# Attention block on one core: maxima of the first two query tiles taken during the projection blocks, Wc slices moved to blocks 2 to 4

## The chip, the cores and the metric

The kernel runs on one core of a Trainium2 chip. The metric is the device time of one execution in microseconds (us). TensorE (PE) multiplies matrices and writes to PSUM banks, VectorE (DVE), ScalarE (ACT) and GpSimd (POOL) work on tiles, and SyncE (SP) issues most of the DMAs. Each engine takes its own instructions in order; semaphores join the engines.

## The reference

One transformer block on x of 2 x 2048 x 512, conditioned on a vector c for each of the two sequences. All of it is float32.

```python
c6 = silu(c) @ Wc + bc                                   # Wc: 512 x 3072
sh_msa, sc_msa, g_msa, sh_mlp, sc_mlp, g_mlp = split(c6, 6)
xm = ln(x) * (1 + sc_msa) + sh_msa
q = (xm @ Wq + bq) / 32; k = xm @ Wk + bk; v = xm @ Wv + bv   # 16 heads of 32
y = softmax(q k^T) v                                     # each head, 2048 x 2048
x = x + g_msa * (y @ Wo + bo)
xm2 = ln(x) * (1 + sc_mlp) + sh_mlp
out = x + g_mlp * (gelu(xm2 @ W1 + b1) @ W2 + b2)
```

## The kernel before

The program has three parts, each a block of instructions that all engines enter and leave together: `project`, `attend`, `feed_forward`.

**Projection.** The 4096 tokens are taken in eight blocks of 512 (k = 0 to 7 in the code; "block 1" to "block 8" here). A block has twelve products, m = 0 to 11: 0 to 7 are queries and keys of four groups of heads (even m queries, odd m keys), 8 to 11 are values. Each product is twelve matmuls of 128 x 512 (high and low parts of the operands, L464 to L466) into one of four banks. Behind product 3 PE transposes the next block (L458). ACT takes a product out of its bank (`take_qk`, L389 and L392; L411 for values), DVE splits it into high and low parts (`split_qk`, L286 a cast, L288 a subtraction) into one of four buffers `qk_out`, and SP stores that to DRAM (L186, `q_parts` and `k_parts`; L194 for values). At the head of a block DVE normalises the next one (`norm`, L257 to L268), and between product 3 and 4 it splits the next block's input (L277, L279). Four products of c with the slices of Wc (`part_rows`, L435; `part_columns`, L444; `part_wide`, L451; the results taken by `mod_columns` and `gate`, L307 to L320) stand between the products of block 8, in the banks `c_bank` and `g_bank`. Ahead of block 8's stores SP issues the last two loads of Wc and nine loads that attention opens with.

**Attention.** There are 32 iterations (2 sequences, 4 groups of four heads, 4 tiles of 512 queries). An iteration has 64 score products (L939), each followed by one of the 64 products that find the maxima of the *next* iteration (L925, into a ring of four banks, reduced by DVE at L839), 64 exponentials on ACT (L820), 16 products with V (L949), and sums on POOL. The maxima run ahead by LEAD = 12. When the 64 are reduced, DVE reduces them once more (L843), PE transposes the result (L931), DVE copies it into one row (L849), and SP loads that row under the queries (`load_row`): then the softmax's subtraction is part of the score product. Since the loop takes maxima one iteration ahead, an opening stands before it: the 64 maxima of iteration 0, its row, and the first twelve of iteration 1. The maxima read copies of their own, `km` (four slices of keys) and `qm` (two tiles of queries), the scores `ks` and `qs`. `load_stacked` (L82) fills each by three DMAs of 0.262 MB.

**The waits that the steps use.** `mm_taken` counts products taken by ACT; a split of product m waits for its own product to be taken, and for `qk_stored`, the store of the product four earlier, to land.

Of the kernel before, what the change touches and what calls it, by code (L numbers as in the profile page):

```python
# [4 lines left out]
F32 = mybir.dt.float32  # L5
# [6 lines left out]
P = 128  # L12
# [14 lines left out]


# [42 lines left out]
class Late:  # L71


    def __init__(self, nc, ctx):
        self.space = [Space(nc, ctx, f"late{n}") for n in range(3)]
        self.wo = ctx.enter_context(nc.sbuf_tensor("wo", [P, KT, H], F32))
# [9 lines left out]
def project(nc, sh, x, c, Wc, bc, Wq, bq, Wk, bk, Wv, bv, b1, bo, b2):  # L86
# [5 lines left out]
    with ExitStack() as ctx:  # L92
# [19 lines left out]
        wc = sb("wc", [P, 2, KT, H])  # L112
        bc_wide = sb("bc_wide", [P, 4, H])
        xb = sb("xb", [P, 2, TT, H])
# [15 lines left out]
        g_bank = pb("g_bank", [P, H])  # L130

# [4 lines left out]
        next_in = sem("next_in")  # L136
# [19 lines left out]
        ROWS_AT = ((0, 2), (1, 3), (2, 4), (3, 5))  # L156
        RESULT_AT = ((1, 2, 0), (2, 3, 0), (3, 4, 0), (4, 4, 1), (5, 5, 0), (6, 5, 1))
# [3 lines left out]
        def _(sp):  # L161
# [3 lines left out]
            sp.dma_start(xb[:, 0, :, :], x_blocks[0]).then_inc(x_in[0], 16)  # L165
            def load_wc(e):
                sp.dma_start(wc[:, e % 2, :, :], wc_parts[PARTS[e]]).then_inc(wc_in[e], 16)
# [5 lines left out]
            sp.dma_start(xb[:, 1, :, :], x_blocks[1]).then_inc(x_in[1], 16)  # L173
# [6 lines left out]
            def store(k, i, q, load_next):  # L180

                for m in range(N_QK):
                    dst = (sh.q_parts, sh.k_parts)[m % 2]
                    group, tok = sp.snap(k // BPB * G + m // 2), sp.snap(k % BPB * TOK)
                    sp.wait_ge(qk_split, 2 + N_QK * k + m + 1)
                    sp.dma_start(dst[bass.ds(group, 1), :, :, bass.ds(tok, TOK)].rearrange("a p s n -> p (a s) n"),  # L186
                                 qk_out[:, m % 4, :, :].bitcast(F32)).then_inc(qk_stored[m % 4], 16)
                    if m == N_QK // 2 and load_next:

                        sp.wait_ge(t_done, KT * (k + 1) + 1)  # L190
                        sp.dma_start(xb[:, q, :, :], x_blocks[k + 2]).then_inc(x_in[q], 16)
# [4 lines left out]
            for i in range(0, NBLK // 2 - 1):  # L196
                for q in range(2):
                    store(2 * i + q, i, q, True)
            store(NBLK - 2, NBLK // 2 - 1, 0, False)
            for e in (4, 5):  # L200
                sp.wait_ge(c_done, e - 1)
                load_wc(e)

            for n in range(3):
                sp.wait_ge(w_split[n], 1)
            for s in qk_stored:
                sp.wait_ge(s, 1 + 16 * BPB * N_QK // 4)
            load_stacked(sp, sh.space[0].parts, sh.q_parts, Q_PARTS, 0, 0, next_in)
            for chunk in range(2):
                load_stacked(sp, sh.space[1 + chunk].parts, sh.k_parts, K_PARTS, 0, chunk * TOK, next_in)  # L210
            store(NBLK - 1, NBLK // 2 - 1, 1, False)
            sp.wait_ge(next_in, 16 * 9)
# [6 lines left out]
        def _(pool):  # L219
# [20 lines left out]
            for k in range(1, NBLK):  # L240
                root(k)

        @block.vector
        def _(v):
# [8 lines left out]
            def norm(k, i, q):  # L253

                v.wait_ge(x_in[q], 16 * i + 16)
                for t in range(TT):
                    last = v.bn_stats(stats[:, t, :], xb[:, q, t, :])  # L257
# [9 lines left out]
                for t in range(TT):  # L267
                    last = v.tensor_scalar(xb[:, q, t, :], xb[:, q, t, :], mv[:, t, 0:1], rstd[:, t:t + 1],  # L268
# [72 lines left out]

            def body(k, i, q, has_next):
                if has_next:
                    norm(k + 1, i + q, 1 - q)
                split_qk(k, range(N_QK // 2))
                if has_next:
                    split_xm(k + 1, 1 - q)
                split_qk(k, range(N_QK // 2, N_QK))

            for i in range(0, NBLK // 2 - 1):  # L350
                for q in range(2):
                    body(2 * i + q, i, q, True)
            body(NBLK - 2, NBLK // 2 - 1, 0, True)
            for m in range(N_QK):
                split_qk(NBLK - 1, (m,))
                for at, e, b in RESULT_AT:
                    if at == m:
                        result(e, b)

        @block.scalar  # L360
        def _(act):
# [34 lines left out]
            def body(k, next_b, has_next):  # L396
                if not has_next:
                    for m in range(N_QK // 2):
                        take_qk(k, (m,))
                        for at, e in ROWS_AT:  # L400
                            if at == m:
                                take_rows(e)
                else:
                    take_qk(k, range(N_QK // 2))
                if has_next:
                    modulate(k + 1, next_b)
                take_qk(k, range(N_QK // 2, N_QK))
# [16 lines left out]
        def _(pe):  # L424
# [4 lines left out]
            def part_rows(e):  # L429
# [4 lines left out]
                for s in range(KT):  # L434
                    last = pe.matmul(c_bank[s * P // KT:(s + 1) * P // KT, :], c_silu[:, s, :], wc[:, e % 2, s, :], start=True, stop=True)  # L435
# [17 lines left out]
            def transposes(k, q):  # L453
                pe.wait_ge(xn_ready, k + 1)
                for t in range(KT):
                    pe.wait_ge(t_taken, KT * k + t + 1)
                    for s in range(TT):
                        last = pe.transpose(t_bank[t % 2][:, s * P:(s + 1) * P], xb[:, q, s, t * P:(t + 1) * P], sh.ident[:, :])  # L458
# [23 lines left out]

            def body(k, q, has_next):
                pe.wait_ge(xm_split, 2 + KT * (k + 1))
                products(k, q, range(N_QK // 2))
                if has_next:
                    transposes(k + 1, 1 - q)
                products(k, q, range(N_QK // 2, PER_BLOCK))
# [8 lines left out]
            for i in range(0, NBLK // 2 - 1):  # L497
                for q in range(2):
                    body(2 * i + q, q, True)
            body(NBLK - 2, 0, True)  # L500
            pe.wait_ge(xm_split, 2 + KT * NBLK)
            for m in range(PER_BLOCK):
                products(NBLK - 1, 1, (m,))
                for at, e in ROWS_AT:
                    if at == m:
                        part_rows(e)
                for at, e, b in RESULT_AT:
                    if at == m:
                        part_columns(e) if e < 4 else part_wide(e, b)


STACK = 3 * DH
Q_PARTS, K_PARTS = (0, 0, 1), (0, 1, 0)
N_IT = B * G * BPB
N_MAX = BPB * HPG * TT
CHUNK = TOK // P
N_SC = HPG * NKT
N_TILES = N_IT * NKT
N_BLOCKS = N_TILES // 2
N_QUADS = N_TILES // 4  # L520
QPI = NKT // 4
LAST_QUAD = N_QUADS - QPI
RING = 5
LEAD, BEFORE = 12, 3
# [7 lines left out]
class MaxRing:  # L532
# [4 lines left out]
    def __init__(self):  # L537
        uses = [("max", 0, n) for n in range(N_MAX)] + [("max", 1, n) for n in range(BEFORE)] + [("row", 0)]
        uses += [("max", 1, n) for n in range(BEFORE, LEAD)]
# [21 lines left out]
def attend(nc, sh, late, x, Wo, W1):  # L561
# [7 lines left out]
    with ExitStack() as ctx:  # L569
# [9 lines left out]
        km_space, qm_space = [*sh.space[1:3], *late.space[0:2]], [sh.space[0], late.space[2]]  # L579
        km = [t.parts for t in km_space]  # L580
        ks = sb("ks", [STACK + 1, HPG, S], F32R)
        qm = [t.parts for t in qm_space]
        qs = [sb(f"qs{u}", [STACK + 1, HPG, TOK], F32R) for u in range(2)]
# [5 lines left out]
        part_max = sb("part_max", [P, 2, HPG * TT, BPB])  # L589
        neg_max = sb("neg_max", [P, HPG * TT])  # L590
        neg_max_row = sb("neg_max_row", [HPG * TT, P], F32R)
# [44 lines left out]
        def _(sp):  # L636
# [3 lines left out]
            def load_ks(group, c):  # L640
                load_stacked(sp, ks[:, :, c * TOK:(c + 1) * TOK], sh.k_parts, K_PARTS, group, c * TOK, ks_in[c])
# [17 lines left out]
            def iteration(i):  # L659
                group, qt = i // BPB, i % BPB  # L660
                more_groups = group + 1 < B * G
                if i + 2 < N_IT:
                    sp.wait_ge(m_done, ring.count["max", i, N_MAX - 1])
# [31 lines left out]
            load_row(0)  # L695
# [15 lines left out]
        def _(pool):  # L711
            for s in (km_in[0], km_in[1], qm_in[0]):
                pool.sem_inc(s, 16 * 3)  # L713
            pool.memset(ks[STACK:STACK + 1, :, :].bitcast(F32), 1.0).then_inc(ones_row, 1)
# [120 lines left out]
        def _(v):  # L835
# [44 lines left out]
            for n in range(N_MAX):  # L880
                maximum(0, n)
            negative(0)
            for n in range(BEFORE):
                maximum(1, n)
            as_row(0)
            for n in range(BEFORE, LEAD):
                maximum(1, n)
# [24 lines left out]
        def _(pe):  # L912
# [15 lines left out]
            def max_transpose(i):  # L928
                pe.wait_ge(neg_ready, i + 1)
# [3 lines left out]
            def scores(i, t, h):  # L933
                if h == 0 and t % CHUNK == 0:
                    pe.wait_ge(ks_in[t // CHUNK], 16 * 3 * (i // BPB + 1))
# [3 lines left out]
                pe.matmul(s_bank[n % 3][:, :], ks[:, h, t * P:(t + 1) * P], qs[i % 2][:, h, :], start=True, stop=True).then_inc(s_done, 1)  # L939
# [49 lines left out]
            for n in range(N_MAX):  # L989
                max_product(0, n)  # L990
            for n in range(BEFORE):
                max_product(1, n)
            max_transpose(0)
            for n in range(BEFORE, LEAD):
                max_product(1, n)
            pe.wait_ge(ones_row, 1)
# [19 lines left out]
def feed_forward(nc, sh, late, x, W2, out):  # L1016
# [4 lines left out]
    with ExitStack() as ctx:  # L1021
# [16 lines left out]
        xb = [late.space[2].plain, sb("xb2", [P, TT, H])]  # L1038
# [7 lines left out]
        gated = sb("gated", [P, TT, H])  # L1046
# [362 lines left out]
def program(nc, x, cond, Wc, bc, Wq, bq, Wk, bk, Wv, bv, Wo, bo, W1, b1, W2, b2, out):  # L1409
    with ExitStack() as ctx:  # L1410
        sh = Shared(nc, ctx)
        project(nc, sh, x, cond, Wc, bc, Wq, bq, Wk, bk, Wv, bv, b1, bo, b2)
        late = Late(nc, ctx)
        attend(nc, sh, late, x, Wo, W1)
# [21 lines left out]
```

## Time and profile before

| | us |
|---|---|
| median of 3 runs (2947.97 to 2952.46) | 2948.42 |
| the profiled execution | 2950.05 |
| its span, first to last instruction | 2948.2 |
| PE busy | 2863.9 (97%) |
| DVE busy | 2033.7 (69%) |
| POOL busy | 1998.3 (68%) |
| ACT busy | 1339.6 (45%) |

A busy share is an average over parts with different limits, so the stretches are to be read one by one. The projection's products run from 27.75 to 334 us, attention's opening from 338 to 382 us, its loop to about 2058 us, and the rest is the feed-forward part. "PEclk" is the granted TensorE clock as a share of 2.4 GHz; 0.50 is 1.2 GHz.

### The profile page before, as it was taken

Reading aid. Unit: us, or ns where it says so; the run is one execution under the profiler, and the core shown is the slowest. Engines: PE = TensorE matmul, PEld = TensorE weight load, DVE = VectorE, ACT = ScalarE, POOL = GpSimd, SP = SyncE. Lnnn points to the kernel's source line nnn. Section 1 sums busy time; section 2 is a strip of 40 time slices with the busy share of each in tenths; the row PEclk is TensorE's granted clock in tenths of the full one; section 3 lists DMA queues with packets and bytes.
Section 4 is the critical chain, followed back from the end, with each engine's and each line's share of the span. In section 5 each row is a group of like instructions: output and inputs, shape, how many; then the busy total and the mean of one; then the engine's idle time right before and its main releaser. Section 6 shows DMA issues by size and latency. Waiting matters only on the chain. (4 is left out here: it accounts for less than half of the span.)

```text
span 2948.2 us, 40747 instructions
## 1 busy us (share of the span) xinstructions
PE 2863.9 (97%) x14713; PEld 1815.9 (62%) x14713; DVE 2033.7 (69%) x3384; ACT 1339.6 (45%) x2535; POOL 1998.3 (68%) x1012
## 2 busy tenths in 40 slices
PE   7999999999999999999999999998699999999998
PEld 5777555555555555555555555552587777777777
DVE  5444587777777777777777777773757757766764
ACT  2222156666666666666666666665111111111111
POOL 1000079999999999999999999996554545545453
PEclk9999789999999999999999999999799999999999
DMA  6444832422414314323324324202201101100000
GB/s 229 171 172 164 212 69 57 97 66 66 110 43 99 90 34 106 79 61 90 72 65 97 81 52 98 69 24 97 104 1 44 43 1 44 43 21 23 29 15 15
DMA packets 152766, 225.19 MB, mean 76 GB/s; under 512 B 31804, under 2 KB 48760, under 8 KB 152568
## 3 DMA queue, kind: packets, MB, share of 16 engines
q1 hardware_dynamic: 123036, 204.81, 25.6%
q10 hardware_dynamic: 29532, 17.79, 2.1%
q8 instruction: 118, 1.93, 0.3%
q14 instruction: 80, 0.66, 0.1%
HBM read 162.30 MB, written 58.97 MB: 75 GB/s over the span
## 5 line engine op out<-in xcount | busy, mean ns | idle before, releaser
L839 DVE TENSOR_REDUCE part_max<-m_bank 128x1 f32<-128x512 f32 x2048 | 1252.1, 679 | 395.0 <-PE m_bank L925 394.9
L820 ACT ACTIVATE probs<-s_bank 128x512 f32<-128x512 f32 x2048 | 1035.3, 626 | 241.7 <-PE s_bank L939 237.6
L939 PE MATMUL s_bank<-qs,ks 97*128 97x512 f32 x2048 | 847.0, 415 | 2.5 <-ACT probs L820 2.2
L722 POOL TENSOR_TENSOR low_sum<-probs 128x1024 f32<-128x1024 f32 x248 | 589.2, 2387 | 121.4 <-ACT probs L820 121.2
L737 POOL TENSOR_TENSOR high_sum<-high_sum,probs 128x1024 f32<-128x1024 f32 x256 | 608.4, 2376 | 42.5 <-ACT probs L820 5.7
L939 PEld LDWEIGHTS s_bank<-qs,ks 97*128 97x128 f32 x2048 | 385.9, 189 | 342.1 <-issue 211.2
L949 PE MATMUL y_bank<-probs,vs 128*32 128x512 f32 x4096 | 497.3, 603 | 0.0
L1315 ACT ACTIVATE h<-up_bank,vecs 128x512 f32<-128x512 f32 x128 | 88.2, 689 | 634.9 <-PE up_bank L1340 634.9
L730 POOL TENSOR_TENSOR high_sum<-probs 128x1024 f32<-128x1024 f32 x128 | 308.0, 2406 | 13.0 <-ACT probs L820 13.0
L949 PEld LDWEIGHTS y_bank<-probs,vs 128*32 128x32 f32 x4096 | 107.5, 109 | 243.7 <-issue 133.6
L1139 POOL TENSOR_TENSOR w_lo<-space_plain,w_hi 128x512 fp32r<-128x512 f32 x64 | 87.3, 1365 | 206.1 <-DVE w_hi L1224 206.1
L768 ACT ACTIVATE d_raw<-m_bank 128x512 f32<-128x512 f32 x124 | 74.2, 598 | 321.3 <-PE m_bank L955 321.3
L1338 PE MATMUL up_bank<-xm_hi,w_hi 128*128 128x512 f32 x512 | 209.6, 409 | 9.0 <-DVE xm_lo L1220 7.3
L925 PE MATMUL m_bank<-space_parts 96*128 96x512 f32 x512 | 209.5, 421 | 4.6 <-POOLq L713 3.3
L925 PE MATMUL m_bank<-late_parts,space_parts 96*128 96x512 f32 x512 | 209.0, 420 | 0.0
L925 PE MATMUL m_bank<-space_parts,late_parts 96*128 96x512 f32 x512 | 207.5, 409 | 1.5 <-DVE part_max L839 0.2
L1338 PE MATMUL acc_bank<-w_hi,h_hi 128*128 128x512 f32 x512 | 202.9, 396 | 4.3 <-DVE h_lo L1236 3.7
L1340 PE MATMUL up_bank<-xm_hi,w_lo 128*128 128x512 f32 x512 | 203.9, 398 | 0.0
L1339 PE MATMUL up_bank<-xm_lo,w_hi 128*128 128x512 f32 x512 | 203.7, 398 | 0.0
L1339 PE MATMUL acc_bank<-w_lo,h_hi 128*128 128x512 f32 x512 | 202.4, 395 | 0.0
L925 PE MATMUL m_bank<-late_parts 96*128 96x512 f32 x512 | 202.3, 395 | 0.0
L1340 PE MATMUL acc_bank<-w_hi,h_lo 128*128 128x512 f32 x512 | 202.2, 395 | 0.0
(141 smaller groups left out, 3797.4 us busy)
## 6 DMA issues: line engine op xcount, KB each, us to landing
qs<-q_parts SPq DMA_DIRECT2D x96, 256.0 KB, 5.6
ks<-k_parts SPq DMA_DIRECT2D x96, 256.0 KB, 5.1
q_parts<-qk_out SPq DMA_DIRECT2D x32, 512.0 KB, 3.4
k_parts<-qk_out SPq DMA_DIRECT2D x32, 512.0 KB, 3.4
xb<-in_x SPq DMA_DIRECT2D x12, 1024.0 KB, 7.5
space_parts<-q_parts SPq DMA_DIRECT2D x48, 256.0 KB, 4.9
space_parts<-k_parts SPq DMA_DIRECT2D x48, 256.0 KB, 4.6
late_parts<-k_parts SPq DMA_DIRECT2D x48, 256.0 KB, 4.5
```

The lines of the kernel that those rows point to most:

```text
L722: pool.tensor_tensor(low_sum[:, (2 * c + half) % 4, :, :], probs[:, first % RING, hs, :], probs[:, (first + 1) % RING, hs, :], ALU.add).th ...
L730: pool.tensor_tensor(high_sum[:, c % 2, :, :], probs[:, 4 * c % RING, hs, :], probs[:, (4 * c + 1) % RING, hs, :], ALU.add).then_inc(high_ ...
L737: pool.tensor_tensor(high_sum[:, c % 2, :, :], high_sum[:, c % 2, :, :], probs[:, (4 * c + r) % RING, hs, :], ALU.add).then_inc(high_step, 1)
L820: act.activation(probs[:, tile % RING, h, :], s_bank[(HPG * tile + h) % 3][:, :], ACT.Exp).then_inc(p_done, 1)
L839: v.tensor_reduce(part_max[:, i % 2, hs, c:c + 1], m_bank[ring.bank["max", i, n]][:, :], AX.X, ALU.max).then_inc(m_taken, 1)
L925: pe.matmul(m_bank[ring.bank["max", i, n]][:, :], qm[i % 2][0:STACK, h, s * P:(s + 1) * P], km[c][0:STACK, h, :], start=True, stop=True).t ...
L939: pe.matmul(s_bank[n % 3][:, :], ks[:, h, t * P:(t + 1) * P], qs[i % 2][:, h, :], start=True, stop=True).then_inc(s_done, 1)
L949: last = pe.matmul(y_bank[h * DH:(h + 1) * DH, :], vs[:, t, h * DH:(h + 1) * DH], probs[:, tile % RING, h, :], start=(t == 0), stop=(t == ...
L1315: act.activation(h[:, j % 2, :], up_bank[j % 2][:, :], ACT.Gelu, bias=sh.vecs[:, ROW_B1 + j:ROW_B1 + j + 1]).then_inc(up_taken, 1)
L1338: pe.matmul(bank, hi_l, hi_r, start=first, stop=False)
L1339: pe.matmul(bank, hi_l, lo_r, start=False, stop=False)
L1340: return pe.matmul(bank, lo_l, hi_r, start=False, stop=last)
```

## The change

All buffers that attention opens with are now laid ahead of the projection, in memory that the projection uses too: `Late` has five spaces instead of three. Wc slices and the first x tiles live where `km`, `qm`, `qs[0]` and `ks[0]` come later. The Wc slices' products move from block 8 to blocks 2, 3 and 4, so that `c_bank` and `g_bank` are free from block 5 on. In blocks 5 to 8 PE takes, behind certain products, two or three of 77 "early" instructions: 64 products for the maxima of iteration 0, twelve of iteration 1, and the transposition that makes the row. They use `c_bank` and `g_bank` in turn; one waits until DVE has taken the one before last. DVE takes those that stand behind product m after it has split product m + 1, up to product 7; those behind 7 to 11 it takes at the end of the block. After block 4's stores SP issues 18 loads for them (all of `km`, both `qm`); ahead of block 8's stores it issues six (`qs[0]`, `ks[0]`), and behind block 8's last store of queries and keys the row. `attend` opens with its scores, and loads the other three slices of keys, all of V and Wo beside them. `ks` is now four tensors, and the score product waits for each slice's row of ones.

The core of the diff:

```diff
+        ROWS_AT = {(1, 0): 2, (1, 4): 3, (2, 0): 4, (3, 0): 5}
+        RESULT_AT = {(1, 2): (2, 0), (1, 6): (3, 0), (2, 2): (4, 0), (2, 5): (4, 1), (3, 2): (5, 0), (3, 5): (5, 1)}
+        EARLY = [(0, n) for n in range(N_MAX)] + [(1, 0), (1, 1), "row"] + [(1, n) for n in range(2, LEAD)]
+        EARLY_ROW = EARLY.index("row")
+        early_at, at = {}, 0
+        for k in range(BPB, NBLK):
+            counts = (0, 0, 0, 0, 2, 2, 2, 2, 2, 2, 3, 3) if k < NBLK - 1 else (2, 2, 2, 2, 2, 0, 2, 1, 2, 2, 3, 3)
+            for m, count in enumerate(counts):
+                early_at[k, m] = range(at, at + count)
+                at += count
...
+            for k in range(NBLK - 1):
+                if k in (1, 2):
+                    sp.wait_ge(c_done, k + 2)
+                    load_wc(k + 3)
+                store(k, k // 2, k % 2, k < NBLK - 2)
+                if k == BPB - 1:
...
+                    load_early(qm[0], sh.q_parts, Q_PARTS, 0, qm_early[0])
+                    for chunk in range(BPB):
...
+                        load_early(km[chunk], sh.k_parts, K_PARTS, chunk, km_early[chunk])
+                    sp.wait_ge(g_taken, LAST_RESULT)
+                    load_early(qm[1], sh.q_parts, Q_PARTS, 1, qm_early[1])
+            sp.wait_ge(t_done, KT * NBLK)
+            load_early(qs0, sh.q_parts, Q_PARTS, 0, next_in)
+            load_early(ks0, sh.k_parts, K_PARTS, 0, next_in)
             store(NBLK - 1, NBLK // 2 - 1, 1, False)
...
+            def early(n):
+                v.wait_ge(em_done, n + 1)
...
+                    v.tensor_reduce(late.part_max[:, i, hs, c:c + 1], m_bank[n % 2][:, :], AX.X, ALU.max).then_inc(em_taken, 1)
...
+            def behind(k, m):
+                split_qk(k, (m,))
+                if (k, m) in RESULT_AT:
+                    result(*RESULT_AT[k, m])
+                for n in early_at.get((k, m - 1), ()):
+                    early(n)
...
+                for m in range(N_QK // 2, N_QK):
+                    behind(k, m)
+                for m in range(N_QK - 1, PER_BLOCK):
+                    for n in early_at.get((k, m), ()):
+                        early(n)
...
+            def early(n):
+                if n < 2:
+                    pe.wait_ge(g_taken, LAST_RESULT)
+                else:
+                    pe.wait_ge(em_taken, n - 1)
...
+                pe.matmul(m_bank[n % 2][:, :], qm[i][0:STACK, h, s * P:(s + 1) * P], km[c][0:STACK, h, :],
+                          start=True, stop=True).then_inc(em_done, 1)
...
+                for m in range(PER_BLOCK):
+                    products(k, q, (m,))
...
+                    for n in early_at.get((k, m), ()):
+                        early(n)
...
-            for c in (2, 3):
-                load_km(0, c)
-            load_qm(1)
-            load_qs(0)
-            for c in range(BPB):
+            load_v(0, 0)
+            for c in range(1, BPB):
                 load_ks(0, c)
                 load_v(0, c)
...
-            for n in range(N_MAX):
-                max_product(0, n)
-            for n in range(BEFORE):
-                max_product(1, n)
-            max_transpose(0)
-            for n in range(BEFORE, LEAD):
-                max_product(1, n)
```

DVE in block 5, from the last split of the next block's input (`xm_lo`) over products 4 to 7 to the next normalisation. Before:

```order
L279 TENSOR_TENSOR xm_lo<-xm,xm_hi 128x512
L286 CAST qk_out<-qk 128x512
L288 TENSOR_TENSOR qk_out<-qk,qk_out 128x512
L286 CAST qk_out<-qk 128x512
L288 TENSOR_TENSOR qk_out<-qk,qk_out 128x512
L286 CAST qk_out<-qk 128x512
L288 TENSOR_TENSOR qk_out<-qk,qk_out 128x512
L286 CAST qk_out<-qk 128x512
L288 TENSOR_TENSOR qk_out<-qk,qk_out 128x512
L257 BN_STATS stats<-xb 128x6 x4
```

The same place now, up to the cast for product 7; L353 and L355 are the cast and the subtraction of a split, L416 the reduction of an early product.

```order
L346 TENSOR_TENSOR xm_lo<-xm,xm_hi 128x512
L353 CAST qk_out<-qk 128x512
L355 TENSOR_TENSOR qk_out<-qk,qk_out 128x512
L353 CAST qk_out<-qk 128x512
L355 TENSOR_TENSOR qk_out<-qk,qk_out 128x512
L416 TENSOR_REDUCE part_max<-c_bank 128x1
L416 TENSOR_REDUCE part_max<-g_bank 128x1
L353 CAST qk_out<-qk 128x512
L355 TENSOR_TENSOR qk_out<-qk,qk_out 128x512
L416 TENSOR_REDUCE part_max<-c_bank 128x1
L416 TENSOR_REDUCE part_max<-g_bank 128x1
L353 CAST qk_out<-qk 128x512
```

The pair of reductions that belongs to the early products behind product 4 stands behind the split of product 5, and so on.

PE in block 5 where product 4 ends and product 5 begins. Before:

```order
L465 MATMUL mm_bank<-xm_lo,w_hi 128x512
L466 MATMUL mm_bank<-xm_hi,w_lo 128x512
L464 MATMUL mm_bank<-xm_hi,w_hi 128x512
L465 MATMUL mm_bank<-xm_lo,w_hi 128x512
L466 MATMUL mm_bank<-xm_hi,w_lo 128x512
```

And now, L543 to L545 being the matmuls of a product and L577 an early one:

```order
L544 MATMUL mm_bank<-xm_lo,w_hi 128x512
L545 MATMUL mm_bank<-xm_hi,w_lo 128x512
L577 MATMUL c_bank<-space_parts 128x512
L577 MATMUL g_bank<-space_parts 128x512
L543 MATMUL mm_bank<-xm_hi,w_hi 128x512
```

Two early products have come between two products of the block.

SP's queue at the end of block 4 and the start of block 5. Before:

```order
L186 DMA q_parts<-qk_out 256x1x512
L186 DMA k_parts<-qk_out 256x1x512
L194 DMA v_rows<-v_out 128x512 x4
L186 DMA q_parts<-qk_out 256x1x512
L186 DMA k_parts<-qk_out 256x1x512
```

And now:

```order
L237 DMA q_parts<-qk_out 256x1x512
L237 DMA k_parts<-qk_out 256x1x512
L249 DMA v_rows<-v_out 128x512 x4
L112 DMA space_parts<-q_parts 32x4x512 x3
L112 DMA space_parts<-k_parts 32x4x512 x6
L112 DMA late_parts<-k_parts 32x4x512 x6
L112 DMA late_parts<-q_parts 32x4x512 x3
L237 DMA q_parts<-qk_out 256x1x512
L237 DMA k_parts<-qk_out 256x1x512
```

Eighteen loads stand between block 4's last V store and block 5's first store.

## Rows read from the trace of the kernel before

**Rows 1.** Stretch: length, PE, PEld, DVE, ACT, POOL busy (instructions), PEclk, DMA share, GB/s.

```profile
184.00:220.00 36.00, 35.41 (x161) 28.38 (x160) 17.92 (x37) 10.81 (x16) 1.01 (x1) 1.00 0.50 175
...
338.00:382.00 44.00, 43.73 (x77) 20.99 (x76) 43.72 (x75) 0.81 (x1) 6.69 (x1) 0.50 0.92 198
...
434.00:486.00 52.00, 51.90 (x304) 27.47 (x304) 39.30 (x68) 34.30 (x69) 48.35 (x22) 1.00 0.16 39
```

**Rows 2.** Timeline, opening: start us, us, engine, line, operation [idle before].

```profile
337.72 8.05 PE L925 MATMUL m_bank<-space_parts 96*128 96x512 f32 x15 [3.33 <-POOLq L713]
...
342.45 34.15 DVE L839 TENSOR_REDUCE part_max<-m_bank 128x1 f32<-128x512 f32 x57
...
382.47 0.63 PE L939 MATMUL s_bank<-qs,ks 97*128 97x512 f32 x1
```

**Rows 3.** Timeline of PE in block 8, first product to last.

```profile
287.60 0.40 PE L464 MATMUL mm_bank<-xm_hi,w_hi 128*128 128x512 f32 x1
...
315.65 1.10 PE L451 MATMUL g_bank<-c_part,select_wide 128*128 128x512 f32 x2 [2.84 <-DVE gates L320]
...
334.00 0.40 PE L466 MATMUL mm_bank<-w_hi,xm_lo 128*128 128x512 f32 x1
```

**Rows 4.** Timeline of block 5: products 0 to 3 and the split behind.

```profile
178.50 0.40 PE L464 MATMUL mm_bank<-xm_hi,w_hi 128*128 128x512 f32 x1
...
189.46 0.39 PE L466 MATMUL mm_bank<-xm_hi,w_lo 128*128 128x512 f32 x1
...
189.89 0.69 ACT L392 ACTIVATE qk<-mm_bank,vecs 128x512 f32<-128x512 f32 x1 [2.11 <-PE mm_bank L466]
...
190.61 0.43 DVE L286 CAST qk_out<-qk 128x512 fp32r<-128x512 f32 x1 [1.64 <-ACT qk L392]
191.07 0.69 DVE L288 TENSOR_TENSOR qk_out<-qk,qk_out 128x512 fp32r<-128x512 f32 x1
191.68 0.42 DVE L277 CAST xm_hi<-xm 128x512 fp32r<-128x512 f32 x1
...
196.19 0.43 DVE L286 CAST qk_out<-qk 128x512 fp32r<-128x512 f32 x1 [0.17 <-ACT qk L389]
```

**Rows 5.** Timeline: a reduction and PE's weight load behind it; weights not loaded ahead.

```profile
338.25 7.26 DVE L839 TENSOR_REDUCE part_max<-m_bank 128x1 f32<-128x512 f32 x12 [13.15 <-PE m_bank L925]
339.00 0.29 PEld L925 LDWEIGHTS m_bank<-space_parts 96*128 96x128 f32 x1 [0.46 <-DVE part_max L839]
...
390.45 0.50 PE L925 MATMUL m_bank<-space_parts,late_parts 96*128 96x512 f32 x1
390.80 0.40 PE L939 MATMUL s_bank<-qs,ks 97*128 97x512 f32 x1
```

**Rows 6.** Timeline and one stretch: stores, loads and who waited for them.

```profile
207.29 8.72 SPq L194 DMA_DIRECT2D v_rows<-v_out  x4
...
214.86 0.40 PE L464 MATMUL mm_bank<-xm_hi,w_hi 128*128 128x512 f32 x1
...
300.82 0.52 SPq L186 DMA_DIRECT2D q_parts<-qk_out  x1
...
313.02 0.43 DVE L286 CAST qk_out<-qk 128x512 fp32r<-128x512 f32 x1 [5.14 <-DMA q_parts<-qk_out]
...
352.00:362.00 10.00, 10.00 (x18) 4.88 (x17) 10.00 (x18) 0.00 (x0) 0.00 (x0) 0.50 1.07 216
```

**Rows 7.** A rest of PE in block 1, and stretches that show the clock.

```profile
44.41 1.79 PE L458 MATMUL t_bank<-ident,xb 128*128 128x128 f32 x8 [2.48 <-ACT xm L378]
...
44.00:46.00 2.00, 1.59 (x9) 1.34 (x10) 1.93 (x4) 1.03 (x2) 0.00 (x0) 0.70 1.01 378
46.00:48.00 2.00, 2.00 (x6) 1.61 (x6) 1.93 (x5) 1.53 (x2) 0.00 (x0) 0.50 1.02 383
48.00:50.00 2.00, 2.00 (x9) 1.58 (x9) 1.25 (x3) 0.03 (x2) 0.00 (x0) 0.94 0.37 137
...
312.00:322.00 10.00, 7.16 (x28) 4.89 (x27) 6.49 (x11) 1.37 (x2) 0.00 (x0) 1.00 0.69 268
```

More of the change, by code:

```diff
@@ L26 @@
 MT = MLP // P
+STACK = 3 * DH
+Q_PARTS, K_PARTS = (0, 0, 1), (0, 1, 0)
+N_IT = B * G * BPB
+N_MAX = BPB * HPG * TT
+CHUNK = TOK // P
+N_SC = HPG * NKT
+N_TILES = N_IT * NKT
+N_BLOCKS = N_TILES // 2
+N_QUADS = N_TILES // 4
+QPI = NKT // 4
+LAST_QUAD = N_QUADS - QPI
+RING = 5
+LEAD, BEFORE = 12, 3
 ROW_BC, ROW_BQ, ROW_BK, ROW_BV, ROW_B1, ROW_C = 0, 6 * KT, 7 * KT, 8 * KT, 9 * KT, 9 * KT + MT
@@ L74, in __init__, with sb, maxima_spaces @@
     def __init__(self, nc, ctx):
-        self.space = [Space(nc, ctx, f"late{n}") for n in range(3)]
-        self.wo = ctx.enter_context(nc.sbuf_tensor("wo", [P, KT, H], F32))
+        def sb(name, shape, dt=F32):
+            return ctx.enter_context(nc.sbuf_tensor(name, shape, dt))
+        self.space = [Space(nc, ctx, f"late{n}") for n in range(5)]
+        self.wo = sb("wo", [P, KT, H])
+        self.part_max = sb("part_max", [P, 2, HPG * TT, BPB])
+        self.neg_max = sb("neg_max", [P, HPG * TT])
+        self.neg_max_row = sb("neg_max_row", [HPG * TT, P], F32R)
+def maxima_spaces(sh, late):
+    return [*sh.space[1:3], *late.space[0:2]], [sh.space[0], late.space[2]]
 def load_stacked(sp, dst, src, parts, group, tok, done):
@@ L130, in project @@
         g_bank = pb("g_bank", [P, H])
+        m_bank = [c_bank, g_bank]
         rows_in, w_in, wide_in = sem("rows_in"), [sem(f"w_in{n}") for n in range(3)], sem("wide_in")
@@ L396, in body @@
             def body(k, next_b, has_next):
[L397 to L407, printed above, removed]
+                for m in range(N_QK):
+                    take_qk(k, (m,))
+                    if (k, m) in ROWS_AT:
+                        take_rows(ROWS_AT[k, m])
+                    if has_next and m == N_QK // 2 - 1:
+                        modulate(k + 1, next_b)
                 for t in range(TT):
@@ L434, in part_rows @@
                 for s in range(KT):
-                    last = pe.matmul(c_bank[s * P // KT:(s + 1) * P // KT, :], c_silu[:, s, :], wc[:, e % 2, s, :], start=True, stop=True)
+                    last = pe.matmul(c_bank[s * P // KT:(s + 1) * P // KT, :], c_silu[:, s, :], wc[e % 2][:, s, :], start=True, stop=True)
                 last.then_inc(c_done, 1)
@@ L496, in _ @@
             transposes(0, 0)
[L497 to L524, printed above, removed]
+            for k in range(NBLK):
+                body(k, k % 2, k < NBLK - 1)
 def due_quad(b):
@@ L537, in __init__ @@
     def __init__(self):
-        uses = [("max", 0, n) for n in range(N_MAX)] + [("max", 1, n) for n in range(BEFORE)] + [("row", 0)]
-        uses += [("max", 1, n) for n in range(BEFORE, LEAD)]
+        uses = []
         for i in range(N_IT):
@@ L577, in sem @@
             return ctx.enter_context(nc.semaphore(name))
[L579 to L583, printed above, removed]
+        km_space, qm_space = maxima_spaces(sh, late)
+        km, qm = [t.parts for t in km_space], [t.parts for t in qm_space]
+        ks = [late.space[4].parts] + [sb(f"ks{c}", [STACK + 1, HPG, TOK], F32R) for c in range(1, BPB)]
+        qs = [late.space[3].parts, sb("qs1", [STACK + 1, HPG, TOK], F32R)]
         vs = sb("vs", [P, NKT, P])
@@ L711, in _ @@
         def _(pool):
[L712 removed]
+            for s in (*km_in, *qm_in, qs_in[0], ks_in[0]):
                 pool.sem_inc(s, 16 * 3)
[L714 removed]
+            pool.sem_inc(row_in[0], 16)
+            for c in range(1, BPB):
+                pool.memset(ks[c][STACK:STACK + 1, :, :].bitcast(F32), 1.0).then_inc(ones_row, 1)
+            pool.wait_ge(ones_row, BPB - 1)
             def low(c, half):
@@ L1045, in feed_forward @@
         h_hi, h_lo = sb("h_hi", [P, 2, TOK], F32R), sb("h_lo", [P, 2, TOK], F32R)
-        gated = sb("gated", [P, TT, H])
+        gated = late.space[4].plain
         acc_bank = [pb(f"acc_bank{t}", [P, H]) for t in range(TT)]
```

143 lines of the change are left out of this document (78 added, 65 removed).

## The prediction

> **What bounds the kernel now.** I read the stretches of the span first, then the timeline of the places that the diff touches. TensorE (PE) is the bound nearly everywhere. In the projection a block lasts 36.36 us (178.50 to 214.86) and PE is busy for 35.41 of 36.00 us at full clock, while VectorE (DVE) has 17.92 us of work; in attention's loop PE is busy for 51.90 of 52.00 us [rows 1, 4, 6]. One place is different: from 338 to 382 us, where the maxima of iteration 0 and twelve of iteration 1 are taken, DVE is busy for 43.72 of 44.00 us and PE, at a granted clock of 0.50, only waits for it, one product per 0.60 us [rows 1, 2]. That opening, from PE's first product at 337.72 to its first scores at 382.47, is 44.75 us long [rows 2]. So moving its 76 products under the projection must pay wherever PE can swallow them at its own pace, 0.233 us each (47 steps from 178.50 to 189.46 take 10.96 us [rows 4]). The question is whether it can. DVE has the time; the order in which it does the work decides.
>
> **The change part by part.**
>
> *A. The opening goes: -44.8 us.* Attention starts with its scores. What it still loads there (a slice of V, then three slices of keys, with V between) comes before it is wanted: the second slice of keys is wanted after four of an iteration's 16 tiles, about 13 us (434 to 486 us hold 69 instructions of ACT, little more than the 64 exponentials of one iteration, so one takes some 52 us [rows 1]), and stands behind 1 MB of loads, 5 us at 216 GB/s [rows 6]. POOL's three memsets and ACT's table load start with the block as before; I put them at nothing, and at 1 us if the first exponentials wait.
>
> *B. The Wc slices leave block 8: -2.8 us.* Block 8 runs from 287.60 to 334.23 (334.00 and one step), 46.6 us, against 12 products of 2.80 us, 33.6 us [rows 3, 4]. Of the 13.0 us more, 2.84 are PE's wait for the gates of a split that waited for a store [rows 3, 6]; the other 10.2 us are the slices' own matmuls, their changes of weights and results, and come back in blocks 2 to 4, where PE is as full. Only the wait is saved. The two loads of Wc that now stand ahead of the stores of blocks 2 and 3 are 1 MB each, 5 us at that rate, and a store has four products' time (11 us) before its buffer is wanted again: nothing.
>
> *C. 77 instructions on PE: +17.2 us.* 76 products and one transposition by 0.233 us are 17.9 us; the last three (0.7 us) lie behind block 8's last product, beside its V stores.
>
> *D. The gate: +44.4 us.* This is the term that decides. A pair of maxima behind product m writes two banks. The next pair, behind product m+1, has to wait on PE until DVE has reduced the last pair; but DVE's order has that reduction *behind the split of product m+1*, which waits for ACT, which waits for that very product to end. So PE, having finished product m+1, stands still while the whole chain runs. Its length is in the rows of block 5 [rows 4]: product 3's last matmul starts at 189.46, its slot ends at 189.69; ACT starts at 189.89, the cast at 190.61, the subtraction at 191.07, and DVE's next instruction at 191.68, 1.99 us behind the slot's end. There the first reduction now stands: 0.68 us, and PE loads weights 0.07 us after one ends (338.25 and 0.68, 339.00 [rows 5]). That is 2.74 us until the pair's first product can start. The second reduction ends 0.60 us later. The pair's second product starts then, with weights that could not be loaded ahead, 0.35 us instead of 0.23 (390.45 to 390.80 [rows 5]): 3.69 us in all, of which 0.47 stand in C. I take 3.2 us for each gated place. How many: in blocks 5 to 7 pairs stand behind products 4 to 9. Product 4's is free (the pair ahead is a block old), 5, 6 and 7 are gated, 8 and 9 are not, since DVE has no splits left. In block 8 products 1 to 4 are gated, 6 is not (no pair behind 5), and the row's transposition behind 7 is. So 9 + 4 places by 3.2 us, and one by 2.8 us: 44.4 us. Nothing hides them: in such a place PE has no other instruction to go on with.
>
> *E. The triples: +5.6 us.* Behind products 10 and 11 stand three, and the third waits for the first's reduction: about 0.40 us to the first's end [rows 4], 0.68 and 0.07 us, 1.15 us from the first's start, where PE would be ready after 0.47; with the weights' 0.1 us that is 0.8 us, seven times (the eighth lies beside the V stores).
>
> *F. Eighteen loads ahead of block 5's stores: +8 us.* They are issued behind the last V store of block 4, about 1.2 us into the next block (216.0 against 214.86 [rows 6]). 18 x 0.262 MB are 4.7 MB, 22 us at 216 GB/s, and the first store of block 5 (0.52 MB) lands behind them some 26 us into the block. The split of product 4 needs that buffer, and stood 17.7 us into the block (196.19 against 178.50 [rows 4]). The nearest case is block 8 of before: a store issued at 300.82 behind nine such loads and two of Wc let its split go at 313.02, after DVE had stood idle for 5.14 us [rows 6]. Here the wait is about 8.5 us at product 4 and moves into the gate of product 5. I take 8 us, 3 if the loads run a quarter faster than that row, 11 if the next stores queue as well.
>
> *G. The clock: +12 us.* In a gated place PE now rests for 2.7 us between two stretches of matmuls. The rows show both outcomes. After 2.48 us of rest behind transpositions the granted clock was 0.70, 0.50 and 0.94 in the next three pieces of 2 us, 3.4 us at half clock in all, which costs half of it, 1.7 us, where PE has work [rows 7]. After 2.84 us in block 8 it stayed at 1.00 [rows 3, 7]. And in the opening, with a product every 0.60 us, it stayed at half throughout [rows 1, 2]. My places lie between: the long rest of F surely falls, of the other thirteen I count about half: 8 dips by 1.5 us. The bounds are 0 and, with 14 dips of 1.7 us, 24 us; with the whole of every gated place's next product at 1.2 GHz (half of 2.4 GHz, so another 2.3 us each, at 14 places) 33 us.
> The Trainium skill, "TensorE: Matmul & The Clock Gate", section "A second HAM failure mode: psum-queue depth-cycling", describes a kernel whose engine makes short pauses between groups of matmuls because it cycles through PSUM banks, and whose clock swings between the two levels for it. By that rule nearly every gated place here would pay; the trace before has one pause of this length that paid and one that didn't.
>
> *Sum.* -44.8 - 2.8 + 17.2 + 44.4 + 5.6 + 8 + 12 = +39.6 us. The profiled execution took 2950.05 us (its span is 2948.2), 1.6 us over the median of 2948.42; so 2989.7 for such an execution, and **2988 us** as a median.
>
> **The rivals.**
> *The clock holds.* If 2.7 us of rest is borne everywhere, as the rest in block 8 was, G falls to nothing: 2976 us. For it: that row. Against: the other two.
> *The clock is low wherever PE is gated.* Then G is 33 us: 3009 us. For it: in the opening half a stream of matmuls did not bring the clock back. Against: between two gates stand 2.8 us of dense matmuls, and behind product 8 the stream is dense again.
> *The gate doesn't bite, and the kernel is faster.* If the reductions of a pair ran as soon as the pair is done, under the next product, D and G would vanish and F would be at most the 3 us that a late store costs by itself: -44.8 - 2.8 + 17.2 + 5.6 + 3 = -22, 2926 us. It decides at one point: whether a pair's reductions stand ahead of or behind the next split on DVE. For it: DVE is idle for half of each block [rows 1]. Against: the order of DVE's instructions in the diff, where the cast and subtraction of the next product come first, and DVE takes its instructions in that order.
> *The opening comes back.* If attention's first scores waited for keys because the 13 loads crowd each other, up to the 20 us that all of them take less the 13 us of four tiles: 7 us more, 2995 us. Against: the order of the loads.
>
> **How the numbers follow.** The forecast, with some dips of the clock, 0.60; the clock holds, 0.18; the clock is low at every gate, 0.10; the opening partly comes back, 0.05; the gate doesn't bite, 0.07. The fixed terms A to E give +19.6 us; with F at 3 and G at nothing the time is 2971, with F at 11 and G at 24 it is 3003; a gate that is shorter than its chain by a tenth takes 4 us off the lower end. The range is 2967 to 3003, and leaves out the last case and half of the third, some 0.15. Faster by over 0.2% (6 us, about what can be told from no change) only where the gate doesn't bite, 0.06; within it 0.02, if the gate bites at half its length and nothing else comes; slower 0.92.
>
> **What would show it.** In the timeline of PE in blocks 5 to 7: behind products 5, 6 and 7 an idle time of some 2.7 us before the first of two products into c_bank and g_bank, released by DVE's reductions, and none behind 4, 8 and 9; in block 8 the same behind 1 to 4 and 7. Blocks 6 and 7 about 52 us long at full clock (36.4 + 4.2 + 9.6 + 1.6), block 5 longer by F, blocks 2 to 4 longer by some 10 us together. The first such idle time in block 5 some 8 us longer than the rest, with DVE waiting for a store of q_parts. The granted clock under 1.00 in some windows of blocks 5 to 8. Attention's first scores some 3 us behind the projection's end, and its loop unchanged. I am wrong if blocks 5 to 7 stay near 41 us, or if PE's idle time there is put down to loads rather than to part_max.

## The result, and the profile after

The changed kernel takes 2998.92 us (median of 4 runs, 2997.66 to 2999.93); the kernel before, on the same chip, 2949.73 us (4 runs). The ratio is 1.0166, 95% interval 1.0148 to 1.0183: slower by 49 us, inside the predicted range, 11 us above the predicted time. The profiled execution took 2997.66 us, its span is 2995.5, 47.3 more than before.

| part | before | after | difference |
|---|---|---|---|
| blocks 2, 3, 4 | 36.37 each | 40.52, 39.27, 39.27 | +9.95 |
| block 5 | 36.37 | 63.17 | +26.80 |
| block 6 | 36.37 | 55.90 | +19.53 |
| block 7 | 36.37 | 54.60 | +18.23 |
| block 8 | 46.63 | 62.04 | +15.41 |
| projection's end to first scores | 48.24 | 4.01 | -44.23 |
| attention from its first scores | 1692.1 | 1692.1 | 0 |
| feed-forward products, first start to last | 865.4 | 867.0 | +1.6 |

(A block is measured from its first product to the next block's first.) The opening is gone, and the four blocks that took it in are 80 us longer.

The stretches of blocks 5 to 8 of the changed kernel, and one of attention's loop; columns as in [rows 1]:

```profile
188.00:251.00 63.00, 46.35 (x180) 34.99 (x178) 22.98 (x40) 11.40 (x17) 0.00 (x0) 0.86 0.64 175
252.00:307.00 55.00, 45.59 (x177) 34.16 (x175) 28.34 (x54) 10.80 (x16) 1.01 (x1) 0.91 0.32 113
308.00:362.00 54.00, 44.40 (x177) 33.47 (x176) 30.07 (x55) 10.70 (x16) 2.81 (x2) 0.94 0.25 95
362.00:424.00 62.00, 48.25 (x165) 35.55 (x165) 22.12 (x39) 7.29 (x11) 0.00 (x0) 0.86 0.35 110
...
482.00:534.00 52.00, 51.89 (x305) 27.48 (x303) 39.25 (x68) 34.29 (x69) 48.04 (x22) 1.00 0.17 42
```

Against [rows 1]: PE, busy for 35.41 of 36.00 us before, now rests for 9 to 17 us in each block, while DVE is busy for 36 to 56% of the time and POOL for almost none. No engine is full. That is the mark of a chain through several engines. The granted clock, 1.00 before, is 0.86 to 0.94. The loop's row is as it was.

The timeline of the changed kernel at block 5's first gate, at a gate of block 6 and at attention's start:

```profile
208.67 0.69 ACT L476 ACTIVATE qk<-mm_bank,vecs 128x512 f32<-128x512 f32 x1 [2.58 <-PE mm_bank L545]
215.59 0.43 DVE L353 CAST qk_out<-qk 128x512 fp32r<-128x512 f32 x1 [9.62 <-DMA q_parts<-qk_out]
...
218.65 0.79 PE L577 MATMUL c_bank<-space_parts 96*128 96x512 f32 x1 [10.01 <-DVE part_max L416]
...
268.63 0.40 PE L577 MATMUL g_bank<-space_parts 96*128 96x512 f32 x1
...
271.44 0.40 PE L545 MATMUL mm_bank<-xm_hi,w_lo 128*128 128x512 f32 x1
271.88 0.69 ACT L476 ACTIVATE qk<-mm_bank,vecs 128x512 f32<-128x512 f32 x1 [2.58 <-PE mm_bank L545]
272.60 0.43 DVE L353 CAST qk_out<-qk 128x512 fp32r<-128x512 f32 x1 [2.12 <-ACT qk L476]
273.06 0.69 DVE L355 TENSOR_TENSOR qk_out<-qk,qk_out 128x512 fp32r<-128x512 f32 x1
273.67 0.68 DVE L416 TENSOR_REDUCE part_max<-c_bank 128x1 f32<-128x512 f32 x1
...
274.26 0.68 DVE L416 TENSOR_REDUCE part_max<-g_bank 128x1 f32<-128x512 f32 x1
...
274.40 0.50 PE L577 MATMUL c_bank<-space_parts 96*128 96x512 f32 x1 [2.57 <-DVE part_max L416]
...
275.00 0.50 PE L577 MATMUL g_bank<-space_parts 96*128 96x512 f32 x1
275.34 0.40 PE L543 MATMUL mm_bank<-xm_hi,w_hi 128*128 128x512 f32 x1
...
428.18 0.77 PE L1008 MATMUL s_bank<-late_parts 97*128 97x512 f32 x1 [2.33 <-POOLq L785]
```

The middle is the predicted chain, link by link. The product's last matmul starts at 271.44 and its slot ends at 271.67. ACT takes the product, DVE casts and subtracts, and only then reduces the pair that stands in `c_bank` and `g_bank`, which it could have read since 269.0 (268.63 and 0.40): DVE stood idle for 2.12 us ahead of that cast with both banks full. PE starts again at 274.40, 2.73 us behind the slot's end; the next product starts at 275.34, 3.67 us behind it.

Three of the groups of waits in 150 to 420 us of the changed kernel; columns: engine, what it wanted, who released it, us in total, times, longest:

```profile
PEld c_bank L577 <- DVE part_max L416: 49.8, 17, 10.5
...
DVE part_max L416 <- PE c_bank L577: 22.8, 10, 4.7
...
DVE qk_out L353 <- DMA q_parts<-qk_out: 9.6, 1, 9.6
```

PE waits for DVE's reductions, and DVE waits for PE: each for the other. The store is late once.

### The profile page after: what moved, and what is told of

Same layout as the page of the kernel before. It is cut to its first block and busy times, and to the rows that moved or that the text cites. A ratio compares the mean times of both kernels' runs of the same rounds, so it can differ in the third digit from the quotient of the medians.

```text
span 2995.5 us, 40758 instructions
## 1 busy us (share of the span) xinstructions
PE 2865.9 (96%) x14713; PEld 1823.4 (61%) x14713; DVE 2038.0 (68%) x3384; ACT 1339.6 (45%) x2535; POOL 1999.8 (67%) x1015
## 5 line engine op out<-in xcount | busy, mean ns | idle before, releaser
L913 DVE TENSOR_REDUCE part_max<-m_bank 128x1 f32<-128x512 f32 x1972 | 1207.7, 681 | 385.8 <-PE m_bank L991 385.8
L1008 PE MATMUL s_bank<-late_parts,ks 97*128 97x512 f32 x768 | 319.2, 416 | 0.2 <-ACT probs L894 0.2
L1008 PE MATMUL s_bank<-qs,ks 97*128 97x512 f32 x768 | 317.9, 417 | 1.5 <-ACT probs L894 1.4
L804 POOL TENSOR_TENSOR high_sum<-probs 128x1024 f32<-128x1024 f32 x128 | 308.1, 2407 | 10.9 <-ACT probs L894 10.6
L1008 PEld LDWEIGHTS s_bank<-qs,ks 97*128 97x128 f32 x768 | 144.6, 189 | 133.1 <-issue 79.6
L1008 PEld LDWEIGHTS s_bank<-late_parts,ks 97*128 97x128 f32 x768 | 144.6, 188 | 122.5 <-issue 80.5
L300 POOL TENSOR_TENSOR rstd<-var_eps,neg_half 128x4 f32<-128x4 f32 x8 | 8.1, 1011 | 292.2 <-DVE var_eps L332 292.2
```

Source lines behind the costliest of these rows:

```text
L804: pool.tensor_tensor(high_sum[:, c % 2, :, :], probs[:, 4 * c % RING, hs, :], probs[:, (4 * c + 1) % RING, hs, :], ALU.add).then_inc(high_ ...
L913: v.tensor_reduce(part_max[:, i % 2, hs, c:c + 1], m_bank[ring.bank["max", i, n]][:, :], AX.X, ALU.max).then_inc(m_taken, 1)
L1008: pe.matmul(s_bank[n % 3][:, :], ks[c][0:STACK + 1, h, s * P:(s + 1) * P], qs[i % 2][0:STACK + 1, h, :], start=True, stop=True).then_inc(s ...
```

## The experiments

Four theories of the parts were on trial: the order on DVE (term D of the sum), the eighteen loads (F), the clock (G), the triples (E). Runs 1 to 3 each change one of them in the changed kernel, run 4 joins the first two, and run 5 takes the triples out of run 4. The kernel before took 2949.73 us beside the changed kernel, 2951.02 beside runs 1 to 4 and 2951.09 beside run 5 and the repetition of run 4, so a difference between runs that were not made side by side is good to 1 or 2 us.

**1. Reductions ahead of the split.**

```diff
             def behind(k, m):
+                for n in early_at.get((k, m - 1), ()):
+                    early(n)
                 split_qk(k, (m,))
                 if (k, m) in RESULT_AT:
                     result(*RESULT_AT[k, m])
-                for n in early_at.get((k, m - 1), ()):
-                    early(n)
```

> Only DVE's order is changed: the reductions of the pair behind product m - 1 stand ahead of the split of product m. Theory (the gate: PE waits in 14 places because the reduction stands behind the split of the product that has just ended): the rests of 2.73 us behind products 5, 6, 7 and behind 1 to 4 and 7 of block 8 vanish (44 us), and with them the clock's dips in blocks 6 to 8 (about 15 us); the wait for the eighteen loads in block 5 stays. About 2940 us, 0.980 of the changed kernel. Rival 1 (DVE has too little time in these blocks, whatever its order): 2985 to 2999 us, PE still waits for part_max. Rival 2 (the loads and their share of the memory slow the blocks): 2990 to 2999 us, with waits put down to stores or loads.

Measured: 2937.62 us (2937.34 to 2940.79), 0.9958 of before (0.9941 to 0.9974). Blocks 5 to 8 take 53.45, 42.16, 43.48 and 38.90 us. Two lines exchanged for two, no instruction more or less, are worth 61 us. Its timeline in block 6:

```profile
261.82 0.69 DVE L355 TENSOR_TENSOR qk_out<-qk,qk_out 128x512 fp32r<-128x512 f32 x1
...
262.43 0.68 DVE L416 TENSOR_REDUCE part_max<-c_bank 128x1 f32<-128x512 f32 x1
...
263.03 0.68 DVE L416 TENSOR_REDUCE part_max<-g_bank 128x1 f32<-128x512 f32 x1
...
263.70 0.40 PE L577 MATMUL c_bank<-space_parts 96*128 96x512 f32 x1
...
263.93 0.39 PE L577 MATMUL g_bank<-space_parts 96*128 96x512 f32 x1
...
264.62 0.43 DVE L353 CAST qk_out<-qk 128x512 fp32r<-128x512 f32 x1 [0.91 <-ACT qk L473]
```

The reductions now stand in time in which DVE waited for ACT, and the pair follows its product on PE without a rest, 0.23 us an instruction. Its stretches:

```profile
188.00:241.00 53.00, 42.18 (x178) 32.76 (x177) 23.99 (x42) 10.79 (x16) 0.00 (x0) 0.90 0.79 212
242.00:283.00 41.00, 39.31 (x174) 30.97 (x174) 27.90 (x54) 10.80 (x16) 1.01 (x1) 1.00 0.43 151
```

With the rests gone the clock is 1.00 but in block 5. There the loads remain: behind product 5 PE rests for 9.30 us, while DVE waits for the store.

```profile
214.48 0.43 DVE L353 CAST qk_out<-qk 128x512 fp32r<-128x512 f32 x1 [9.98 <-DMA q_parts<-qk_out]
...
216.29 0.80 PE L577 MATMUL c_bank<-space_parts 96*128 96x512 f32 x1 [9.13 <-DVE part_max L416]
```

**2. The loads spread.** `qm[0]` and the first slice of keys stay behind block 4; the second slice goes ahead of block 5's V stores, the third behind block 5, the fourth and `qm[1]` behind block 6.

```diff
-                    for chunk in range(BPB):
...
+                    load_chunk(0)
+                if k == BPB:
+                    load_chunk(2)
+                if k == BPB + 1:
+                    load_chunk(3)
                     sp.wait_ge(g_taken, LAST_RESULT)
```

> Only SP's order is changed: of the eighteen loads behind block 4, six stay there, three come ahead of block 5's V stores, three behind block 5, six behind block 6. Theory: the long rest of PE in block 5 (10.2 us behind product 5) shrinks to the 2.73 us of the other gated places, 7.5 us, and the clock's first fall, 10 us at half, becomes a shorter one or none, 2 to 4 us; block 5 falls from 63.2 to about 53 us, the rest is as it is: 2988 to 2990 us. Rival (the loads are the main cost): 2960 us or less. Rival (the clock and the gates take what the loads give back): 2997 us.

Measured: 2989.27 us (2986.13 to 2991.75), 1.0129 of before (1.0113 to 1.0144), 9.7 less than with the loads in a row. Its timeline at block 5's first gate, and beneath it the stretch of that block:

```profile
209.39 0.43 DVE L361 CAST qk_out<-qk 128x512 fp32r<-128x512 f32 x1 [2.11 <-ACT qk L484]
...
211.19 0.50 PE L585 MATMUL c_bank<-space_parts 96*128 96x512 f32 x1 [2.57 <-DVE part_max L424]
```
```profile
188.00:245.00 57.00, 47.95 (x180) 35.92 (x178) 22.81 (x40) 11.23 (x17) 0.00 (x0) 0.88 0.51 152
```

The long rest has become one like the others, so the store behind the loads was its cause. But the block is 57.43 us long where some 53 were expected: the clock is nearly as low as it was, 0.88 against 0.86, and where the fall of the clock used to lie mostly inside the long rest, it now lies on work. The time is the expected one, but not its working, so the hit is in part luck: block 5 was to give 10 us and gave 5.7, and blocks 5 to 8 together gave 6.9 in the profiled execution.

**3. The rests filled.** In every gated place nine matmuls stand ahead of the pair, into a bank that no one reads then; their result is not used.

```diff
+                    if (k, m) in GATED:
+                        pe.wait_ge(t_taken, 2 + KT * min(k + 2, NBLK))
+                        for _ in range(9):
+                            pe.matmul(t_bank[0][:, :], w_hi[:, 0, 0, 0:P], xm_hi[:, q, 0, :], start=True, stop=True)
```

> In each of the 14 gated places PE does nine matmuls of no use (into a transposition's bank that is free there) ahead of the early product that waits: about 2.1 us of the 2.73 us that it rests otherwise. Order, waits and loads are those of the changed kernel. Theory (the rests lower the clock, and that costs 18 us beside the rests themselves): the granted clock stays at 1.00 in blocks 6 to 8, products there take 2.57 us from first to last matmul start, and the time falls by 10 to 16 us, to 2983 to 2989 us, though PE does 126 matmuls more; the fall behind the long rest in block 5 stays. Rival (the dips cost next to nothing, since PE waits anyway): 2999 us or a few more.

Measured: 2982.25 us (2976.77 to 2984.39), 1.0103 of before (1.0087 to 1.0118), 16.7 less than without them, just over the 10 to 16 expected; the profiled executions differ by 13.3. Its timeline at the gate of block 6, and the stretches of blocks 5 to 8:

```profile
271.46 2.26 PE L594 MATMUL t_bank<-xm_hi,w_hi 128*128 128x512 f32 x9
...
273.45 0.68 DVE L416 TENSOR_REDUCE part_max<-c_bank 128x1 f32<-128x512 f32 x1
...
274.19 0.49 PE L577 MATMUL c_bank<-space_parts 96*128 96x512 f32 x1 [0.47 <-DVE part_max L416]
```
```profile
188.00:251.00 63.00, 51.16 (x208) 38.92 (x206) 23.16 (x41) 11.39 (x17) 0.00 (x0) 0.92 0.66 176
252.00:302.00 50.00, 47.15 (x203) 36.02 (x201) 27.50 (x53) 10.33 (x16) 1.01 (x1) 1.00 0.35 123
303.00:354.00 51.00, 48.15 (x205) 36.63 (x205) 29.93 (x55) 10.48 (x16) 2.81 (x2) 1.00 0.27 103
355.00:409.00 54.00, 50.62 (x207) 37.89 (x206) 21.91 (x39) 7.30 (x11) 0.00 (x0) 1.00 0.40 127
```

The gate is as long as it was (the pair starts 2.73 us behind its product's slot), PE does more work, and the kernel is faster: what these 126 matmuls give back is the clock alone. It is 1.00 in blocks 6 to 8, and falls once in block 5, behind the long rest, which nine matmuls don't fill. Blocks 6 and 7 take 51.74 us, block 8 54.92, together 14.1 us less than in the changed kernel; block 5, with its fall, takes 62.83, 0.3 less.

**4. Both causes taken away:** the edits of 1 and 2 together, measured twice, the second time beside run 5.

> DVE's order of e1 and SP's of e2 together. Theory: gates, dips and the wait for loads are all gone; what the early work still costs is PE's own 17 us and the triples' 5.6 us, against 44.8 us of the opening: some 24 us under the kernel before, about 2926 us. Rival (DVE's time): no better than 2980 us.

> The joined run (reductions of a pair ahead of the next split, eighteen loads spread over blocks 5 to 8) once more, beside the run without triples on the same chip: 2925 to 2931 us, blocks 5 to 8 of 42.2, 42.2, 43.4 and 38.9 us, one short rest near 0.8 us behind product 5 of block 7, where a memset of 2048 columns on GpSimd stands beside a split on DVE that takes 2 us in place of 0.42.

Measured: 2927.84 us (2925.34 to 2931.41) and 2927.74 us (2926.51 to 2929.66), 0.9922 (0.9907 to 0.9937) and 0.9921 (0.9907 to 0.9934) of before. It is 71 us under the changed kernel and 23 under the one before. The stretches of blocks 5 and 6 and, beneath, the timeline in block 7 (of the first of the two runs):

```profile
187.00:229.00 42.00, 40.31 (x179) 31.80 (x178) 23.33 (x41) 11.39 (x17) 0.00 (x0) 1.00 0.69 207
229.00:271.00 42.00, 40.30 (x179) 31.74 (x179) 28.91 (x56) 10.79 (x16) 1.01 (x1) 1.00 0.51 169
```
```profile
284.52 0.42 DVE L352 CAST xm_hi<-xm 128x512 fp32r<-128x512 f32 x1
...
285.52 1.80 POOL L316 MEMSET late_parts<- 1x2048 f32 x1 [9.11 <-PE t_bank L545]
...
285.58 2.03 DVE L352 CAST xm_hi<-xm 128x512 fp32r<-128x512 f32 x1
...
288.26 0.42 DVE L352 CAST xm_hi<-xm 128x512 fp32r<-128x512 f32 x1
```

Blocks 5 and 6 take 42.17 and 42.16 us, 5.8 more than before: 18 instructions by 0.233 us and two triples by 0.8. In block 7 one rest of 0.84 us is left, behind product 5. DVE is late there by the 1.6 us that a cast lost beside a memset on POOL.

**5. No triples:** the joined run, with a pair behind product 3 in place of the third instruction behind products 10 and 11.

```diff
-            counts = (0, 0, 0, 0, 2, 2, 2, 2, 2, 2, 3, 3) if k < NBLK - 1 else (2, 2, 2, 2, 2, 0, 2, 1, 2, 2, 3, 3)
+            counts = (0, 0, 0, 2, 2, 2, 2, 2, 2, 2, 2, 2) if k < NBLK - 1 else (2, 2, 2, 2, 2, 1, 2, 2, 2, 2, 2, 2)
```

> The order and the loads as in the run that joins the two (reductions of a pair ahead of the next split, eighteen loads spread), and in addition no triple: in blocks 5 to 7 two early transpositions stand behind each of products 3 to 11, in block 8 two behind every product but the sixth, which has one. Theory (a third transposition is not covered by the products beside it and costs 0.8 us in each of seven places, with nothing else hidden behind it): 7 x 0.8 = 5.7 us less than the joined run beside it, some 2922 us, blocks 5 and 6 near 40.6 us each, no rest and no fall of the clock in blocks 5 to 8 but at their boundaries. Rival (a pair behind product 3 stands too early: its pieces of q, or DVE's reductions beside the first splits of the block, come late): a rest of 1 to 3 us behind product 3 in each block takes the gain back, 2925 to 2931 us. Rival (the triple's time goes to the next pair's wait): same as the joined run within 2 us.

Measured: 2928.41 us (2925.11 to 2929.68), no different from the joined run beside it: the first rival's time, and its mechanism in part. (The early "transpositions" of the expectation are the early products.) Its timeline in block 5:

```profile
202.68 0.39 PE L585 MATMUL g_bank<-space_parts 96*128 96x512 f32 x1
...
205.32 0.69 DVE L354 TENSOR_TENSOR xm_lo<-xm,xm_hi 128x512 fp32r<-128x512 f32 x1
...
205.93 0.68 DVE L424 TENSOR_REDUCE part_max<-c_bank 128x1 f32<-128x512 f32 x1
...
206.67 0.49 PE L585 MATMUL c_bank<-space_parts 96*128 96x512 f32 x1 [0.80 <-DVE part_max L424]
```

The triples' time is gone, but the pair behind product 3 is written while DVE splits the next block's input; its reductions come 3.0 us later, and the pair behind product 4 waits for them, 0.96 us and more weights not loaded ahead. So the rest stands behind product 4, not 3; in block 7, where the slowed cast stands ahead of those reductions, it is 2.56 us. Block 5 takes 41.94 us against 42.25 in the joined run beside it, block 8 is 0.6 us shorter, and blocks 5 to 8 together are 1.0 us shorter. Attention then starts 5.3 us behind the last instruction on PE, where the joined run has 2.3, and that takes the gain back and more. SP waits there for the last V store to land, 3.4 us against 1.5 in the joined run; the store took 3.9 us against 2.0. Why it was late in this execution stays open. So the triples' price is read from the traces, and no run shows their 5.7 us as a gain in time.

## Why the prediction was right, and where it was off

The forecast case came, with all its steps. By terms, in us (the profiled executions):

| term | predicted | measured | from |
|---|---|---|---|
| A, the opening | -44.8 | -44.2 | 48.24 to 4.01 |
| B, Wc out of block 8 | -2.8 | -3.1 | -13.03 there, +9.95 in blocks 2 to 4 |
| C, 77 instructions | +17.2 | +17.2 | 0.23 us each in run 1 |
| D, the gate | +44.4 | +44.2 | 13 places of 3.66 to 3.67 us at full clock, slot's end to next product, 0.47 of it in C; one of 2.84, 0.23 in C |
| E, triples | +5.6 | +5.7 | 1.51 against 0.70, seven times |
| F, loads ahead of stores | +8 | +7.5 | the first rest is 10.18 us, 2.73 of it in D |
| G, the clock | +12 | +18.4 | what is left of the projection's 89.9 |
| feed-forward | 0 | +1.6 | may be scatter |

*A, B and E* held within 0.6 us. Attention opened 4.0 us behind the projection, with none of the crowding that the fourth rival needed, and its loop didn't change.

*D* was read from one place of the trace before [rows 4, 5] and came out within 0.02 us a place (2.74 and 3.69 predicted, 2.73 and 3.67 measured): a chain of instructions on engines that do nothing else in that time is as long as its rows say. The rests stand behind products 5, 6 and 7 of blocks 5 to 7, and 1 to 4 and 7 of block 8, and none behind 4, 8 and 9. Run 1 shows the cause: with the order alone exchanged they go.

*F* held as well, by the row of block 8 [rows 6]. DVE waited 9.62 us for the store. What did not hold is its price in the rival where the gate doesn't bite: I put a late store at 3 us there, and run 1 shows a rest of 9.30 us behind product 5 and a fall of the clock behind it. A split that waits for its store holds up the reductions queued behind it on DVE, in whichever order they come. Between runs 1 and 4 the loads are worth 9.8 us, 11.3 of block 5. So that rival's 2926 us needed both edits, and with both of them 2927.8 was measured.

*G* is the mis-sized term: 18.4 us, where 12 were put, inside its bounds of 0 to 24. I counted 8 dips by 1.5 us. The trace of after has ten falls of the clock in blocks 5 to 8, at 1.8 us each, so both the count and the price were too low. Six last 3.4 us, as long as the one they were sized by [rows 7], three 6.8 and one 10.2, together 51 us at half clock (the shares of the four stretches above give the same: 0.14 x 63, 0.09 x 55, 0.06 x 54 and 0.14 x 62, doubled). They cost 18 and not 26 us because in 8.1 us of that time PE had no matmul, 6.6 of them in the long rest, and because the second product of a pair starts some 0.60 us behind the first at either clock (218.65 and 219.24, 274.40 and 275.00), as it waits for DVE. What made three falls twice as long stays open: one (280.3 to 287.1) has the next gate's rest in it, but the other two (232.5 to 239.3 and 392.9 to 399.7) stand behind the last gate of a series, with PE at work. Run 3 tests the term by itself: with the rests filled, blocks 6 to 8 are 14.1 us shorter at a clock of 1.00, and blocks 6 and 7 take 51.74 us where the prediction put about 52 at full clock; the fall in block 5 stays, and block 5's 63.17 us less 51.74 and the 7.45 of F leave 4.0 for it. That is 18.1 us. The Trainium skill, "TensorE: Matmul & The Clock Gate", section "A second HAM failure mode: psum-queue depth-cycling", describes a clock that swings because of frequent short pauses between groups of matmuls; the trace agrees, with ten falls in fourteen gated places.

The rest of the 10.9 us between 2988 and 2998.9: 6.4 from G, 1.6 in the feed-forward part, whose code is the same (its PE is busy for 840.75 of 874 us, before for 839.80, at a clock of 0.98 in both; over the eight traces its products take 865.4 to 867.5 us, so this may be scatter), and 2.9 from the step between an execution and a median: the profiled one was 1.6 us over the median then and 1.3 under it now. The smaller terms cancel.

## What to carry to other kernels

Spare time on an engine is of use only if the engine's own order lets the work into it: ask of each instruction that is moved there what stands ahead of it in that queue, and whether that waits for the engine which the moved work is to release. Here the reduction that frees a bank stood behind a split that needs the next product, and 61 of the 71 us by which the change missed its best form came back by exchanging two lines. Price a rest of TensorE with its clock as well, and in a series of rests count most of them: ten of fourteen brought a fall here, where I had counted eight.

## What the runs showed of the hardware that I had not expected

Matmuls whose result no one reads made a kernel faster: 126 of them, in thirteen rests of 2.73 us and one of 10.18, brought 2998.92 down to 2982.25 us, with the granted clock at 1.00 in blocks 6 to 8 in place of 0.86 to 0.94. Rests of that length, a product of 2.8 us apart, were enough to lower it in every one of blocks 5 to 8, though not at each rest: ten falls stand beside fourteen rests.

A cast of 128 x 512 on DVE, 0.42 us elsewhere, took 2.03 us when it started 0.06 us after a memset of 2048 columns on POOL (1.80 us), and ended 0.29 us behind it; in the changed kernel the same cast takes 2.03 as well, beside the same memset. The Trainium skill, "SBUF — State Buffer", section "Who interferes with whom", says that a cast can take the pair of ports that DVE shares with GpSimd, and that whichever starts second is blocked for the whole of the other's instruction; the trace agrees but for 0.13 us, 0.42 and the memset's remaining 1.74 us being 2.16 against the measured 2.03.
